# One interleaved program for projections, causal attention, cross-attention preparation and first maxima; feed-forward weights quantised during the rounds

## The diff under test

The first three blocks and the part of the fourth ahead of the rounds become one block, `attend`. A plan lists small tasks (layer norm, transposes, projections, keys and values, key features, queries, query features, maxima) and puts each into a half of a group (`mid` or `end`) of causal attention; every engine walks the same plan in order. A task's PSUM bank is `aux_ps`, the bank that two score buffers don't need (bank 3 of the scores, until tile 10), or in the last tile any bank of the scores. Causal attention's output has one PSUM buffer in place of two, ScalarE makes all copies of transposed probabilities, and buffers are placed by hand on top of each other. The 68 maxima stand in groups 15 to 42. The 2 MB of feed-forward weights are loaded in the cross-attention block; ScalarE sums their absolute values in round 0, and GpSimd quantises a quarter of a weight in each of rounds 2 to 9. The rounds and the feed-forward part are otherwise as before. The core of the diff, blank lines left out:

```diff
+LEAD = 16
+PER = TILES // QB
+CTX_GROUPS = [(a, min(a + 4, KT)) for a in range(0, KT, 4)]
+QK_ORDER = [0, 1, 3, 2, 5, 4, 7, 6]
...
+class Plan:
...
+            banks = (4, 3) if g < first_group(10) else (4,) if g < first_group(15) else (4, 0, 1, 2, 3)
+            if g == first_group(10):
+                self.third = last.get(3)
+            if g == first_group(15):
+                for bank in range(4):
+                    last[bank] = ("scores", 0)
...
+    def write(self):
+        add = self.add
+        add(-2, "ln0 nm0 turn0 turn1 qk0 qk1 wp0 wq0 v0 v1 ln1 ln2 ln3")
+        add(-1, "ctx0 ctx1 kv0 kv1 kv2 kv3")
+        add(0, "nm1 ctx2 ctx3 kv4 kv5 turn2 turn3")
+        add(1, "kv6 kv7 qk3 ctx4 ctx5")
...
+        add(5, "kv12 kp0 turn4 turn5")
+        add(6, "qk5 pk0 qn0 un0")
+        add(7, "qk4 kh0 kh1 kh2 kh3 qm0")
+        add(8, "v4 v5 kf0 kf1 kh4 kh5")
...
+        add(13, "kf11 kf12 feats0 qs1 turn6 turn7")
+        add(14, "qk7")
+        add(16, "qk6 qn1")
+        add(17, "v6 v7 qm1")
+        add(18, "qt2 qt3")
+        add(19, "q2 q3")
+        add(first_group(12) + 1, "qn2")
+        add(first_group(12) + 2, "qm2")
+        add(first_group(12) + 3, "qt4 qt5")
+        add(first_group(13) + 1, "q4 q5")
+        add(first_group(13) + 3, "feats1")
+        units = [("max", (0, j)) for j in range(NMAX)]
+        for g in range(15, NG):
+            opening = g == first_group(GROUP[g][0])
+            if g in (15, 18, 19):
+                wide = 3
+            elif g < 20:
+                wide = 0
+            else:
+                wide = 1
+            for where in ((self.end,) if opening else (self.mid, self.end)):
+                for n in range(wide):
+                    if units:
+                        where[g].append(units.pop(0))
+                        if not units:
+                            where[g].append(("fm", 0))
+        assert not units
+        done = first_group(15)
+        extra = [("max", (1, j)) for j in range(LEAD)]
+        self.mid[done + 1] += extra[0:2]
+        self.end[done + 1] += extra[2:4]
+        self.mid[done + 2] += [("rows", 0)] + extra[4:6]
+        self.end[done + 2] += extra[6:8]
+        self.mid[done + 3] += extra[8:10]
+        self.end[done + 3] += extra[10:12]
+        self.end[NG] += [("qn", 3)] + extra[12:14] + [("qm", 3)] + extra[14:16]
+        add(NG, "qt6 qt7 q6 q7")
...
+def attend(nc, cross, area, x_sb, ident, ident_b, ident_h, ones_f, stats, meanvar, std, rstd, preload, sem, v_steps, p_steps,
+           x, ctx_in, mask, wa, wx, bx, cw, cb, cos, sin, cw_sb, cb_sb):
...
+            def exps(i):
+                act.wait_ge(bias_ready, i + 1)
+                if i < 4:
+                    act.wait_ge(probs_clear, i + 1)
+                if i >= 2:
+                    act.wait_ge(tp_full, THROUGH[i - 2])
+                nc.scalar.activation(probs[i % 2][:, 0:width(i)], s_ps[:, 0:width(i)], ACT.Exp, bias=bias[:, i:i + 1],
+                                     scale=SCALE, accum_out=total[:, i:i + 1]).then_inc(probs_ready, 1)
+            def copy_group(g):
+                act.wait_ge(tp_full, g + 1)
+                if g >= 4:
+                    act.wait_ge(pv_done, g - 3)
+                n = len(GROUP[g][1]) * P
+                nc.scalar.activation(probsT[:, g % 4, 0:n], tp[g % 2][:, 0:n], ACT.Copy).then_inc(tp_copied, 1)
+            act.wait_ge(consts, 9)
+            preload(ACT.Sqrt)
+            tasks(PLAN.end[-2])
+            exps(0)
+            tasks(PLAN.end[-1])
+            for g, (i, tiles) in enumerate(GROUP):
+                copy_group(g)
+                if g == min(first_group(i) + 1, THROUGH[i] - 1) and i + 1 < TILES:
+                    exps(i + 1)
+                tasks(PLAN.mid[g])
+                tasks(PLAN.end[g])
+            tasks(PLAN.end[NG])
...
+            def keys_values(kt):
+                k = keys_in(kt)
+                if kt == 0:
+                    dve.wait_ge(wx_loaded, 32)
+                    dve.wait_ge(tail_clear, 1)
+                dve.wait_ge(kv_full, kt + 1)
+                both = aux("kv", kt)
+                nc.vector.tensor_tensor(k_f[0:k, kt, :], both[0:k, 0:D], bx_sb[0:k, 1, :], ALU.add).then_inc(kv_read, 1)
...
+            def row_max(i):
+                dve.wait_ge(s_full, i + 1)
+                v_steps.then(nc.vector.tensor_reduce(neg_row[:, i:i + 1], s_ps[:, 0:width(i)], AX.X, ALU.max, negate=True))
+                nc.vector.tensor_scalar(bias[:, i:i + 1], neg_row[:, i:i + 1], SCALE, None, ALU.mult).then_inc(bias_ready, 1)
+            def residual(i):
+                dve.wait_ge(probs_ready, i + 1)
+                v_steps.then(nc.vector.reciprocal(total_inv[:, i:i + 1], total[:, i:i + 1]))
+                dve.wait_ge(pv_done, THROUGH[i])
+                nc.vector.scalar_tensor_tensor(x_sb[:, i, :], o_ps[:, 0:D], total_inv[:, i:i + 1], x_sb[:, i, :],
+                                               ALU.mult, ALU.add).then_inc(x1_done, 1)
+                dve.wait_ge(x1_done, i + 1)
+                v_steps.then(nc.vector.bn_stats(stats[:, i, :], x_sb[:, i, :]))
+                v_steps.then(nc.vector.bn_aggr(meanvar[:, i, :], stats[:, i, :]))
+            tasks(PLAN.end[-2])
+            row_max(0)
+            tasks(PLAN.end[-1])
+            for g, (i, tiles) in enumerate(GROUP):
+                if g == first_group(i):
+                    if i + 1 < TILES:
+                        row_max(i + 1)
+                    if i:
+                        residual(i - 1)
+                tasks(PLAN.mid[g])
+                tasks(PLAN.end[g])
+            residual(TILES - 1)
+            tasks(PLAN.end[NG])
...
+            def bank(kind, n, part=0):
+                last_use = PLAN.before[kind, n, part]
+                if last_use:
+                    pe.wait_ge(*freed(last_use))
+                return aux(kind, n, part)
...
+                    if kind == "turn":
+                        tb, c = divmod(n, CH)
+                        pe.wait_ge(normed1, PER * (tb + 1))
+                        to = bank("turn", n)
+                        for t in range(PER):
+                            last = nc.tensor.transpose(to[:, t * P:(t + 1) * P], normed[:, t, c * P:(c + 1) * P], ident[:])
+                        last.then_inc(turn_full, 1)
...
+                    elif kind == "max":
+                        r, j = n
+                        h, t, c = FLAT[j]
+                        if j == 0:
+                            pe.wait_ge(cross.feats_read, r + 1)
+                            pe.wait_ge(kf_copied, KT)
+                        half = slice(h % 2 * HALF_ROWS, h % 2 * HALF_ROWS + C_ROW)
+                        to, pair = bank("max", n), (r % GROUPS * HG + h) // 2
+                        if c < WIDE:
+                            last = nc.tensor.matmul(to, q_feats[r][half, h // 2, t * P:(t + 1) * P], key_feats[half, pair, c * BANK:(c + 1) * BANK],
+                                                    start=True, stop=True)
+                        else:
+                            for t in range(QT):
+                                last = nc.tensor.matmul(to[:, t * TAIL:(t + 1) * TAIL], q_feats[r][half, h // 2, t * P:(t + 1) * P],
+                                                        key_feats[half, pair, c * BANK:S2], start=True, stop=True)
+                        last.then_inc(cross.max_mm, 1)
...
+            def scores(i):
+                if i:
+                    pe.wait_ge(probs_ready, i)
+                if i == 11:
+                    pe.wait_ge(*freed(PLAN.third))
...
+            def values(g, half):
+                i, tiles = GROUP[g]
+                mine = tiles[:2] if half == 0 else tiles[2:]
+                if half == 0:
+                    pe.wait_ge(tp_copied, g + 1)
+                    pe.wait_ge(v_copied, tiles[-1] // 2 + 1)
+                    if tiles[0] == 0 and i:
+                        pe.wait_ge(x1_done, i)
+                for j in mine:
+                    n = j - tiles[0]
+                    k = min(P, width(i) - j * P)
+                    last = nc.tensor.matmul(o_ps[:, 0:D], probsT[0:k, g % 4, n * P:(n + 1) * P], v_sb[0:k, j, :],
+                                            start=j == 0, stop=g == THROUGH[i] - 1 and j == tiles[-1])
+                    if j == tiles[-1]:
+                        last.then_inc(pv_done, 1)
+            pe.wait_ge(consts, 9)
+            tasks(PLAN.end[-2])
+            scores(0)
+            tasks(PLAN.end[-1])
+            for g, (i, tiles) in enumerate(GROUP):
+                if g == first_group(i):
+                    pe.wait_ge(probs_ready, i + 1)
+                    if i + 1 < TILES:
+                        scores(i + 1)
+                transposes(g)
+                if g:
+                    values(g - 1, 0)
+                tasks(PLAN.mid[g])
+                if g:
+                    values(g - 1, 1)
+                tasks(PLAN.end[g])
+            values(NG - 1, 0)
```

(187 more changed lines are left out.)

1186 lines of the change are left out of this document (531 added, 655 removed).

## What the kernel has to compute

```python
def attn(x, Wq, Wk, Wv):                    # one head, d = 256, T = 2048
    Q, K, V = x @ Wq.T, x @ Wk.T, x @ Wv.T
    scores = rotate(Q) @ rotate(K).T / sqrt(d)
    scores = where(tril(ones((T, T)), k=1), scores, -inf)
    return softmax(scores) @ V
def xattn(x_q, ctx, mask, ...):             # 16 heads of 16, 1601 keys
    q, k, v = heads(x_q @ Wq.T + bq), heads(ctx @ Wk.T + bk), heads(ctx @ Wv.T + bv)
    scores = q @ k.T / sqrt(16) - 10000.0 * (1.0 - mask)
    return merge(softmax(scores) @ v)
def weight_quant(w):
    scale = 1.0 / clip(mean(abs(w)), 1e-05)
    return clip(round(w * scale), -1, 1) / scale
x = x + attn(layernorm(x), ...)
x = x + xattn(layernorm(x), ctx, mask, ...)
x = x + ffn(layernorm(x), w1, conv_w, conv_b, w2)   # both weights through weight_quant
```

## Baseline

| | before |
|---|---|
| median of 3 runs | 967.59 us (959.43 to 968.54) |
| profiled execution, own time | 963.3 us |
| its span | 961.5 us |
| PE busy | 857.2 us (89%) |
| DVE busy | 730.3 us (76%) |
| ACT busy | 631.1 us (66%) |
| POOL busy | 194.4 us (20%) |
| mean granted TensorE clock | 0.948 |

### Its profile

One profiled execution on the slowest core, in us unless ns is written; L12 is line 12 of the kernel. 1 busy time (PEld: TensorE's weight loads), 2 busy tenths in 40 slices (PEclk: granted clock), 3 DMA queues, 4 the chain that ended last, 5 costly groups with the idle time before them and its releaser, 6 DMA issues. The chain is left out here.

```text
span 961.5 us, 17775 instructions
## 1 busy us (share of the span) xinstructions
PE 857.2 (89%) x7058; PEld 377.3 (39%) x7058; DVE 730.3 (76%) x1373; ACT 631.1 (66%) x1145; POOL 194.4 (20%) x245
## 2 busy tenths in 40 slices
PE   5989999997857999999999999999999999757664
PEld 2646666774453222232223223222223222235453
DVE  6644232326647999999999999999999995669873
ACT  1222222221121069999999999999999999946786
POOL 1479300003012000110101010110011000450554
PEclk9979999998987579999999999999999999979998
DMA  9200000000000000000000000000000000000002
GB/s 326 88 0 1 1 1 1 0 1 1 0 1 1 0 2 2 2 2 2 2 2 2 2 2 2 3 2 2 2 2 2 2 2 2 1 1 1 1 12 77
DMA packets 8561, 13.29 MB, mean 14 GB/s; under 512 B 989, under 2 KB 6814, under 8 KB 8222
## 3 DMA queue, kind: packets, MB, share of 16 engines
q1 hardware_dynamic: 8334, 11.36, 3.5%
q10 hardware_dynamic: 144, 0.79, 0.2%
HBM read 9.92 MB, written 2.10 MB: 12 GB/s over the span
## 5 line engine op out<-in xcount | busy, mean ns | idle before, releaser
L1182 DVE TENSOR_REDUCE part_max<-m_ps 128x1 f32<-128x512 f32 x768 | 464.8, 679 | 11.2 <-PE m_ps L1266 9.0
L1156 ACT ACTIVATE xprobs<-xs_ps 128x512 f32<-128x512 f32 x805 | 429.0, 597 | 27.1 <-PE xs_ps L1290 13.6
L1301 PE MATMUL xo_ps<-xprobs,values_sb 128*32 128x256 f32 (+1 forms) x3328 | 268.2, 393 | 15.6 <-ACT outT L1137 6.8
L1266 PE MATMUL m_ps<-key_feats,q_feats 50*128 50x512 f16 x768 | 250.7, 402 | 2.2 <-ACT q_feats L1121 1.1
L1290 PE MATMUL xs_ps<-q_feats,key_feats 52*128 52x512 f16 x805 | 243.0, 386 | 0.3 <-ACT xprobs L1156 0.3
L1301 PEld LDWEIGHTS xo_ps<-xprobs,values_sb 128*32 128x32 f32 (+1 forms) x3328 | 67.5, 108 | 155.2 <-ACT xprobs L1156 131.3
L1290 PEld LDWEIGHTS xs_ps<-q_feats,key_feats 52*128 52x128 f16 x805 | 53.2, 95 | 167.1 <-ACT xprobs L1156 135.9
L455 ACT ACTIVATE probsT<-tp 128x512 f32<-128x512 f32 (+3 forms) x34 | 18.7, 550 | 114.2 <-PE tp L403 114.2
L462 DVE TENSOR_REDUCE neg_max<-s_ps 128x1 f32<-128x129 f32 (+15 forms) x16 | 20.7, 1292 | 84.9 <-PE s_ps L395 84.9
L414 PE MATMUL o_ps<-v_sb,probsT 128*128 128x256 f32 x302 | 75.3, 386 | 0.0
L1266 PEld LDWEIGHTS m_ps<-key_feats,q_feats 50*128 50x128 f16 x768 | 52.2, 94 | 35.6 <-DVE part_max L1182 32.0
(11 more groups left out here) (198 smaller groups left out, 995.1 us busy)
## 6 DMA issues: line engine op xcount, KB each, us to landing
x_sb<-x_dram SPq DMA_DIRECT2D x4, 512.0 KB, 9.0
out_dram<-x_sb SPq DMA_DIRECT2D x8, 256.0 KB, 2.1
ctx_sb<-ctx_in_dram SPq DMA_DIRECT2D x1, 1536.0 KB
cos_sb<-cos_dram SPq DMA_DIRECT2D x4, 256.0 KB, 8.9
sin_sb<-sin_dram SPq DMA_DIRECT2D x4, 256.0 KB, 8.5
w1f<-w_dram SPq DMA_DIRECT2D x1, 1024.0 KB, 10.2
w2f<-w_dram SPq DMA_DIRECT2D x1, 1024.0 KB, 11.8
q_feats<-max_rows SPq DMA_DIRECT2D x64, 2.0 KB
```

The source lines that it names most:

```text
L1156: nc.scalar.activation(probs[n % 2][0:keys, h, :], score_bank(r, k, h)[0:keys, :], ACT.Exp, scale=1.0 / GAIN).then_inc(exps_done, 1)
L1182: nc.vector.tensor_reduce(parts[:, t, h, c:c + 1], bank[:], AX.X, ALU.max).then_inc(max_read, 1)
L1266: last = nc.tensor.matmul(bank[:], q_feats[r % GROUPS][half, h // 2, t * P:(t + 1) * P], key_feats[half, pair, c * BANK:(c + 1) * BANK], s ...
L1301: last = nc.tensor.matmul(o_ps[h * 32:(h + 1) * 32, cols], values_sb[0:keys, k, g * HG + h, :], probs[n % 2][0:keys, h, cols], start=k == ...
```

## Expected

The front, limited by different engines in its parts, should become TensorE-bound as VectorE's work hides under TensorE's. About 55 us gained, less 17 us of stalls and about 4 us of weight sums, nets about 34 us: 933 us, range 908 to 954.

## Timing with the edit

New time over old: 1.0175, so slower.

| | before | after |
|---|---|---|
| median | 967.63 us (959.43 to 968.54, 4 runs) | 981.96 us (979.03 to 987.76, 4 runs) |
| profiled execution, own time | 963.3 us | 984.66 us |
| span | 961.5 us | 982.7 us |
| first scores of the rounds | 342.3 us | 360.2 us |
| from there to the end | 619.2 us | 622.5 us |

The ratio is 1.0175, with a 95% interval of 1.0097 to 1.0252: the changed kernel is slower, by 1 to 2.5%. In the two traces 17.9 us of the 21.2 us are lost ahead of the rounds, and 3.3 us behind that point.

The account below looks back on a forecast made before the run.

Parts of the forecast that it names:

- 55 us: Ahead of the rounds: total gain from idle time, slow clock, the maxima and 3 us at the start of attention.
- 17 us for new stalls: Ahead of the rounds: estimated cost of few spare banks, single output buffer, one engine order, serial end and ScalarE function switches.
- The gain of 22 us on the 68 maxima: First maximum to first score of the rounds: of 39 us all goes but the matmuls, taken as 17 us.
- The upper bound of 0.39 us: The maxima's matmuls: 394 ns each by the profile, 27 us for 68; 17 us was taken because successive ones overlap.
- the 25 us of idle time in the preparation: Preparation of cross-attention: the change takes away about 25 us of TensorE's idle time.
- 5 us of slow clock: Preparation of cross-attention: the change takes away some 5 us of TensorE's slow clock.
- the single output buffer: Merged front: one of the named sources of new short stalls, within the 17 us for all.
- The serial end: Last tile's norm, transposes and queries: a named source of new stalls, within the 17 us for all.
- The rival: Early groups: TensorE waits at one or two banks for every hand-over, stalls pass 70 us, about 985 us; slower got 0.04.
- The two weight sums in the first round: In the rounds: two sums over 2,048 elements cost about 4 us on ScalarE, by 1,025 ns per 1,024 elements.
- GpSimd's quantising: In the rounds: claimed to be off the path, with no cost given.

Follow-up runs that it names:

- a first other order alone: Changed kernel with Wq's norm preparation and moments of row blocks 1 to 3 put between the first two projections, banks as before: 984.74 us, ratio 1.0256.
- banks, pairs and an early order: Changed kernel with more spare banks, first 18 maxima two by two, and context transposes, values and first keys right behind the first two projections: 966.44 us, ratio 1.0034.
- both banks and order: Changed kernel with four, then three spare PSUM banks, and norm preparation and moments between the first two projections: 975.88 us, ratio 1.0174.

## Afterwards

### Why the prediction was wrong

The prediction was 933 us, 908 to 954 us, faster by a net 34 us. Measured were 981.96 us, a ratio of 1.0175. By the traces the rounds begin 17.9 us later; a gain of 38 us was forecast there (55 us less 17 us for new stalls), so 56 us are to be explained.

**The main cause of the slower time is the opening of the merged program, up to the third tile's values.** The first 48 us of TensorE's columns were done at 99.5 us, against 71.7 us in the kernel before, a loss of 27.8 us, of which later parts won some 10 us back. In the opening TensorE was busy for 67.8 of 101.3 us at a granted clock of 0.87, waiting for spare PSUM banks (8.3 us on the reader of the projections' banks), for context copies behind a row maximum that stood behind three norms (6.5 us) and for small VectorE steps (5.1 us). That was for 49.5 us of columns at full clock, with 33.5 us of idle time. The old program did 44.5 us of them, its projections, in 62 us with eight banks to itself and 13.3 us of idle time; about 11 us in either are the wait for the first rows. With banks of the scores that the first tiles don't need, pairs of maxima and another order of the first tasks, same work, this stretch shrank to 82.3 us, the rounds began 23.9 us earlier, and the kernel took 966.44 us, 15.5 us less than the changed one by the medians and a ratio of 1.0034 (1.0002 to 1.0066) to the kernel before. More banks alone shortened the opening by 7.7 us, a first other order alone by 2.8 us, the two together by 10.4 us, so there the gains add. What share of the rest is the order's was not measured; one part of the opening's loss is VectorE's small steps under GpSimd's clearing of large tiles. In the changed kernel the cast of the mask took 4.01 us there, against 0.18 us beside an idle GpSimd, right ahead of the sum that TensorE then waited 1.8 us for and of the row maximum before the context copies.

**The gain of 22 us on the 68 maxima** (39 us from the first maximum to the first score of the rounds, less 17 us for their matmuls). This term failed. The mechanism was right, VectorE's work vanished under TensorE's; the size was off. With the maxima put back behind attention, attention was 38.7 us shorter, and they then took 41 us. So moving them inside was worth 1.3 us at the rounds' start, and 4.6 us by the medians, not 22. One maximum costs TensorE 0.49 us where nothing waits, for 0.21 us of columns, and the surplus shows where it breaks a run of float32 matmuls; the 18 in tiles 8 and 9 cost 16 us, with waits for banks and 6.8 us at half clock. The upper bound of 0.39 us that the prediction set aside, 27 us in all, was itself too low. That is 21 of the 56 us.

**The 17 us for all new stalls** was the other mis-sized term: it would have had to be about 50 us. The forecast that the 25 us of idle time in the preparation and 5 us of slow clock would go assumed that a merged program keeps TensorE fed. It was idle for 62.6 us up to the rounds, against 43.2 us before, for the same 248 us of columns. The idle time was moved and added to. Of the stalls that the prediction named, the single output buffer cost 1.4 us of waits, and ScalarE changed its function ten times up to the rounds instead of four, 1.28 us each, one of them ahead of the context copies in the opening. The large part that was located is the opening's: banks, pairs and an early order won 23.9 us back by the traces. The serial end was seen rightly in kind: 13.6 us from attention's last matmul to the rounds, 8.0 of them busy, at a clock of 0.75.

**The rival was named, and given too little.** The prediction's strongest way to a slower kernel was early groups in which every hand-over goes through one or two banks, with stalls over 70 us and 985 us. In kind that is what happened; it got a chance of 0.04. That 985 us lies so near to 981.96 us is in part luck: all new stalls came to about 50 us, and 21 us came from the maxima. The plan in the diff gives the early tasks two banks, a projection takes both, and the profile before had the four reads of 680 ns each; 2.7 us of wait for each such hand-over could have been summed.

**The slow clock** adds to such waits. The granted clock was 0.84 at 39 to 101 us, after 19.5 us of idle time in the first 39, and the opening's matmuls were busy for 67.8 us instead of the 59.1 us that the same ones took at a clock of 0.96. The Trainium skill, page "TensorE: Matmul & The Clock Gate", section "A second HAM failure mode: psum-queue depth-cycling", states that short idle spells between matmul groups that cycle through PSUM banks can make the clock fall again and again. This trace agrees in kind: the half clock came four times in the first 101 us (27.3 us in all), each time in or behind a wait of 2.7 to 5.3 us, and with more banks, pairs and the early order 6.8 us were left there.

**The two weight sums in the first round, put at about 4 us on ScalarE.** Right by size: the first round took 36.1 us instead of 32.1 us by its first exponentials, and most rounds after it 31.2 us in either kernel. The two sums (name, count, busy, mean ns):

```profile
L1297 ACT ACTIVATE w_size<-w1f 128x2048 f32<-128x2048 f32 x1 | 1.9, 1912 | 0.0
L1297 ACT ACTIVATE w_size<-w2f 128x2048 f32<-128x2048 f32 x1 | 1.9, 1909 | 0.0
```

GpSimd's quantising, 43.5 us in eight rounds, left these at 31.2 us: off the path, as predicted. In attention before, GpSimd was busy for 42.8 of 156 us beside a TensorE busy for 153.4, so little could be gained by moving it away; no run shows that alone.

What stays open: the medians of the kernel before differ by 4 to 8 us between comparisons, and the times are taken from single traces, so steps of a few us behind the opening are not settled. What the last 8.7 us of the opening are is not known either. Whether a split of attention that doesn't break its float32 runs would make the maxima a gain was not tried.

### What to carry to other kernels

Before merging a stage with idle time into a full one, sum each task's hand-over at the banks it will really have: columns, plus the readers' time wherever the next task needs the same bank. Price a small matmul between others from starts inside such a mix, not from its columns; here it was 0.49 us for 0.21 us, and hiding 0.6 us of VectorE work behind it gained next to nothing. And in one fixed order for five engines, judge a mended wait by when a fixed amount of work is done: more banks took 7.2 us from one wait and, as others grew, 3.1 us from all of them in the opening, which was 7.7 us shorter, as the matmuls' busy time fell by 4.6 us with a higher clock.

### What the runs showed of the hardware

A single float16 matmul of 512 columns between halves of a float32 run cost TensorE 0.49 us by the starts, without any wait for another engine, where back to back its columns are worth 0.21 us.

A cast of 13 elements took VectorE 4.01 us: it began under a rotation of GpSimd and ended with the clearing of a large tile that followed at once, at 36.21 and 36.17 us. The cast had not got in between the two.

```profile
32.20 4.01 DVE L664 CAST mask_parts<-mask_f 128x13 f16<-128x13 f32 x1
```

```profile
33.31 2.86 POOL L591 MEMSET values_sb<- 128x3328 f32 x1
```

With both banks and order the same cast took 1.20 us, under a rotation alone. In the run with the early order GpSimd was idle beside it, and it took 0.18 us; there the clearing caught another small step, which took 0.17 us elsewhere:

```profile
28.20 3.65 DVE L624 TENSOR_SCALAR var_eps<-meanvar 128x4 f32<-128x4 f32 x1
```

```profile
28.94 2.88 POOL L591 MEMSET values_sb<- 128x3328 f32 x1
```

The ends are 31.85 and 31.82 us. A TENSOR_REDUCE of PSUM and the first statistics of a norm, beside the clearings that followed in the changed kernel, took their usual 0.42 and 1.40 us. The Trainium skill, page "SBUF — State Buffer", section "Who interferes with whom", states that VectorE and GpSimd contend for a shared pair of ports as an exclusive lock, and that the loser blocks fully; a VectorE step with at most one input from SBUF takes part only in a two-port mode. The two pairs of ends fit that; in which mode the steps ran the traces don't show, and no run isolates it.
